# Window attention at the end of a four-layer kernel: scores of a quad of units on four row tiles, mixes behind the next quad's scores

## The edit

`scores` now computes a quad of units (four) in one call, each block on the four row tiles of 32 partitions in turn, into four PSUM banks, one for each unit; it waits until VectorE has read all four units of the quad before. `mix_up` does the two mixes of a quad in one call, placed behind the scores of the next quad. The exponentials are kept for a whole batch (`pt` has four pairs and not two). The bank of `od` is given up: the outputs of `turn_mixed` and `go_down` share the bank of `mix_t`, with waits for that. The orders of the engines are rearranged accordingly, and `turn_mixed` of a batch comes two batches behind it and not one.

```diff
@@ -3074,7 +3074,6 @@
     U = NB
     QUAD = 4
     LOWS = 8
-    LEAD = 4
     HB = NB // 2
     VP = WV + 32 - WD1 + 1
     LASTG = (GROUPS - 1) * GROUP
@@ -3092,16 +3091,17 @@
         w = mem.wa
         v = sb("v", [P, 2, NB, VP])
         low = mem.ctxt[:, :, :].rearrange("p c (l x n) -> p (c l) x n", l=LOWS // HC, x=QUAD)
-        pt = sb("pt", [P, 2, QUAD, 2, P])
+        pt = sb("pt", [P, U // 2, QUAD, 2, P])
         top = sb("top", [P, LOWS, QUAD])
         mt = sb("mt", [P, 2, QUAD * P])
         inv = sb("inv", [P, QUAD, 4])
         mixed = mem.tail.mixed
         by_token = sb("by_token", [P, 2, H])
         ot = sb("ot", [P, HC, P])
-        score = [bank(f"score{j}") for j in range(3)]
+        score = [bank(f"score{r}") for r in range(QUAD)]
         turned = [bank(f"turned{j}") for j in range(2)]
-        mix_t, back, od = bank("mix_t"), bank("back"), bank("od")
+        mix_t, back = bank("mix_t"), bank("back")
+        od = mix_t
 
         padded = Signal(ctx, nc, "wa_padded")
         made = signal("made", HC)
@@ -3142,19 +3142,12 @@
 
                 def batch(t, j, final=False):
                     for k in range(U):
-                        if k < U - LEAD:
-                            lower(t, j, k + LEAD)
-                        elif not final:
-                            lower(t, j + 1, k + LEAD - U)
-                        if k < HC and not final:
-                            spread(t, j + 1, k)
+                        lower(t, j, k)
+                        if k in (1, 3) and not final:
+                            spread(t, j + 1, k // 2)
 
                 pool.sem_inc(made.sem, HC)
-                for k in range(LEAD):
-                    lower(0, 0, k)
-                batch(0, 0)
-                batch(0, 1)
-                for t in range(1, B // 2 - 1):
+                for t in range(B // 2 - 1):
                     batch(t, 0)
                     batch(t, 1)
                 norm.root(pool, 0, 0, LASTG)
@@ -3166,17 +3159,16 @@
                 for s in (scored, turn, mixed_s, backed, turn_o, downed):
                     pe.sem_inc(s.sem, s.credit)
 
-                def scores(t, j, k):
-                    u, first = divmod(k, QUAD)
-                    if k == 0:
+                def scores(t, j, u):
+                    if u == 0:
                         pe.wait_ge(made.sem, made.at(t, HC * j + HC - 1))
                         pe.wait_ge(keyed.sem, keyed.at(t, 2 * j + 1))
-                    pe.wait_ge(biased.sem, biased.at(t, j * U + k - (1 if k == 0 else 2)))
+                    pe.wait_ge(biased.sem, biased.at(t, j * U + QUAD * u - 1))
                     for x in range(QUAD):
-                        for r in (first, first + 1):
+                        for r in range(QUAD):
                             kv_half, pair = divmod(r, 2)
                             rows = slice((2 * pair + kv_half) * 32, (2 * pair + kv_half + 1) * 32)
-                            last = pe.matmul(score[(QUAD * u + r) % 3][:, x * P:(x + 1) * P], w.qd[rows, j % 2, QUAD * u + x, :], w.keys[rows, j % 2, QUAD * u + x, :],
+                            last = pe.matmul(score[r][:, x * P:(x + 1) * P], w.qd[rows, j % 2, QUAD * u + x, :], w.keys[rows, j % 2, QUAD * u + x, :],
                                              start=True, stop=True)
                             if x == QUAD - 1:
                                 last.then_inc(scored.sem, 1)
@@ -3188,21 +3180,23 @@
                         last = pe.transpose(turned[k % 2][:, x * P:(x + 1) * P], low[:, k % LOWS, x, :], mem.ident[:, :])
                     last.then_inc(turn.sem, 1)
 
-                def mix_up(t, j, pair):
-                    u, kv_half = divmod(pair, 2)
-                    if pair == 0:
+                def mix_up(t, j, u):
+                    if u == 0:
                         pe.wait_ge(padded.sem, 1)
                         pe.wait_ge(v_read[j % 2].sem, (t + j // 2) * 32 + 32)
-                    if kv_half == 0:
-                        pe.wait_ge(mt_moved.sem, mt_moved.at(t, 2 * j + u - 1))
-                    pe.wait_ge(pt_moved.sem, pt_moved.at(t, j * U + 2 * pair + 1))
-                    for x in range(QUAD):
-                        columns = pt[:, pair % 2, x, :, :].rearrange("p j (c k q) -> p (j c) k q", c=2, q=QB)
-                        for k in range(4):
-                            head = kv_half * 4 + k
-                            last = pe.matmul(mix_t[32 * k:32 * k + 32, x * P + kv_half * 64:x * P + kv_half * 64 + 64],
-                                             v[:, j % 2, QUAD * u + x, head * WD1:head * WD1 + 32], columns[:, :, k, :], start=True, stop=True)
-                    last.then_inc(mixed_s.sem, 1)
+                        if 2 * t + j >= 2:
+                            pe.wait_ge(added.sem, added.at(t, j - 2))
+                    pe.wait_ge(mt_moved.sem, mt_moved.at(t, 2 * j + u - 1))
+                    for kv_half in range(2):
+                        pair = 2 * u + kv_half
+                        pe.wait_ge(pt_moved.sem, pt_moved.at(t, j * U + 2 * pair + 1))
+                        for x in range(QUAD):
+                            columns = pt[:, pair, x, :, :].rearrange("p j (c k q) -> p (j c) k q", c=2, q=QB)
+                            for k in range(4):
+                                head = kv_half * 4 + k
+                                last = pe.matmul(mix_t[32 * k:32 * k + 32, x * P + kv_half * 64:x * P + kv_half * 64 + 64],
+                                                 v[:, j % 2, QUAD * u + x, head * WD1:head * WD1 + 32], columns[:, :, k, :], start=True, stop=True)
+                        last.then_inc(mixed_s.sem, 1)
 
                 def turn_back(t, j, u):
                     pe.wait_ge(mt_moved.sem, mt_moved.at(t, 2 * j + u))
@@ -3211,9 +3205,9 @@
                         last = pe.transpose(back[:, x * P:(x + 1) * P], mt[:, u, x * P:(x + 1) * P], mem.ident[:, :])
                     last.then_inc(backed.sem, 1)
 
-                def turn_mixed(t, j):
+                def turn_mixed(t, j, moved):
                     pe.wait_ge(token_read[j % 2].sem, (t + j // 2) * 16 + 16)
-                    pe.wait_ge(added.sem, added.at(t, j - 1))
+                    pe.wait_ge(mt_moved.sem, mt_moved.at(t, moved))
                     for c in range(HC):
                         last = pe.transpose(od[:, c * P:(c + 1) * P], by_token[:, j % 2, c * P:(c + 1) * P], mem.ident[:, :])
                     last.then_inc(turn_o.sem, 1)
@@ -3225,28 +3219,29 @@
                     last.then_inc(downed.sem, 1)
 
                 def batch(t, j, before=2, final=False):
-                    for k in range(U):
-                        if k % 2 == 0:
-                            if k < U - LEAD:
-                                scores(t, j, k + LEAD)
-                            elif not final:
-                                scores(t, j + 1, k + LEAD - U)
-                        turn_probs(t, j, k)
-                        if k % 2 == 0 and k > 0:
-                            mix_up(t, j, k // 2 - 1)
-                        if k == 0 and before >= 1:
-                            mix_up(t, j - 1, U // 2 - 1)
-                        if k == 1 and before >= 2:
+                    for u in range(2):
+                        turn_probs(t, j, QUAD * u)
+                        turn_probs(t, j, QUAD * u + 1)
+                        if u == 0:
+                            scores(t, j, 1)
+                        elif not final:
+                            scores(t, j + 1, 0)
+                        if u == 1:
+                            mix_up(t, j, 0)
+                        elif before >= 1:
+                            mix_up(t, j - 1, 1)
+                        turn_probs(t, j, QUAD * u + 2)
+                        if u == 0 and before >= 2:
+                            turn_mixed(t, j - 2, 2 * (j - 1) + 1)
+                        turn_probs(t, j, QUAD * u + 3)
+                        if u == 1:
+                            turn_back(t, j, 0)
+                        elif before >= 1:
+                            turn_back(t, j - 1, 1)
+                        if u == 0 and before >= 2:
                             go_down(t, j - 2)
-                        if k == 2 and before >= 1:
-                            turn_back(t, j - 1, 1)
-                        if k == 6:
-                            turn_back(t, j, 0)
-                        if k == 7 and before >= 1:
-                            turn_mixed(t, j - 1)
-
-                for k in range(0, LEAD, 2):
-                    scores(0, 0, k)
+
+                scores(0, 0, 0)
                 batch(0, 0, before=0)
                 batch(0, 1, before=1)
                 for t in range(1, B // 2 - 1):
@@ -3255,7 +3250,8 @@
                 t = B // 2 - 1
                 batch(t, 0)
                 batch(t, 1, final=True)
-                mix_up(t, 1, U // 2 - 1)
+                mix_up(t, 1, 1)
```

(54 more changed lines are left out.)

## The computation

```python
q = heads(concat([ssm, x], -1) @ Wq, 32)          # 32 heads of width 8
k, v = heads(x @ Wk, 8), heads(x @ Wv, 8)         # 8 key heads, each shared by 4 query heads
sk, sv = heads(ssm @ Wsk, 8), heads(ssm @ Wsv, 8)
kcat, vcat = concat([rep(sk), rep(k)], 2), concat([rep(sv), rep(v)], 2)
scores = einsum('bhqd,bhkd->bhqk', q, kcat) / sqrt(8) + alibi      # T = 128
# a query sees the last 64 positions of the context and the last 32 of its own sequence
scores = where(mask, scores, -inf)
o = einsum('bhqk,bhkd->bhqd', softmax(scores), vcat)
out = merge_heads(o) @ Wo
```

## The kernel as it stood

| | us |
|---|---|
| median of 3 runs | 2065.53 |
| lowest, highest | 2063.44, 2075.02 |
| span of the profiled execution | 2074.5 |
| PE busy over the span | 1853.4 (89%) |
| DVE busy | 1266.8 (61%) |
| ACT busy | 1026.9 (50%) |
| POOL busy | 730.7 (35%) |

### One profiled run, no edit

One profiled execution on the slowest core, in us unless ns is written; L12 is line 12 of the kernel. 1 busy time (PEld: TensorE's weight loads), 2 busy tenths in 40 slices (PEclk: granted clock), 3 DMA queues, 4 the chain that ended last, 5 costly groups with the idle time before them and its releaser, 6 DMA issues. The chain is left out here.

```text
span 2074.5 us, 42486 instructions
## 1 busy us (share of the span) xinstructions
PE 1853.4 (89%) x12207; PEld 1251.6 (60%) x12216; DVE 1266.8 (61%) x4137; ACT 1026.9 (50%) x2698; POOL 730.7 (35%) x707
## 2 busy tenths in 40 slices
PE   7999999998999888878999989969978799999755
PEld 4677777775565566545666766735545557777533
DVE  6666666665777344656343334368979545656698
ACT  5555555553333443312444434348879524444586
POOL 3333333331000202566455555533300106676410
PEclk9999999999999898979999999989999898999998
DMA  8990000000000000253777776510010111211100
GB/s 305 283 274 1 0 0 0 0 1 0 0 0 0 1 1 33 76 197 120 170 162 169 169 155 136 92 59 2 2 64 1 64 43 26 42 39 36 43 18 24
DMA packets 145607, 145.55 MB, mean 70 GB/s; under 512 B 49376, under 2 KB 133568, under 8 KB 145344
## 3 DMA queue, kind: packets, MB, share of 16 engines
q1 hardware_dynamic: 122432, 113.81, 19.5%
q0 software_dynamic: 23040, 30.01, 8.2%
HBM read 137.12 MB, written 66.44 MB: 98 GB/s over the span
## 5 line engine op out<-in xcount | busy, mean ns | idle before, releaser
L1709 POOL DMA_INDIRECT expert_sums<-moe_rows_in,moe_to x128 | 198.2, 1549 | 158.7 <-DMA expert_sums<-moe_rows_in,moe_to 91.9
L1782 PE MATMUL moe_gate<-moe_places,moe_xt 128*128 x512 | 175.3, 465 | 3.4 <-issue 1.9
L3329 DVE CUSTOM_DVE_ANT_0 ctxt<-wa_score,early 128x128 f32<-128x128 f32 x512 | 114.2, 286 | 101.3 <-PE wa_score L3179 101.3
L1975 DVE COPY moe_ht_e<-moe_turned 128x256 f32<-128x256 f32 x128 | 54.4, 425 | 193.9 <-PE moe_turned L1790 192.5
L570 ACT ACTIVATE ga_prob<-ga_score,ga_neg_max 128x128 f32<-128x128 f32 x256 | 99.6, 390 | 125.7 <-DVE ga_neg_max L443 125.7
L3141 POOL TENSOR_TENSOR ctxt<-ctxt,wa_top 128x512 f32<-128x512 f32 x128 | 131.6, 1040 | 75.4 <-DVE wa_top L3329 75.4
L2065 POOL TENSOR_TENSOR ln_rstd<-ln_var,half 128x4 f32<-128x4 f32 (+1 forms) x16 | 21.5, 1346 | 362.1 <-DVE ln_var L2061 362.1
L190 POOL TENSOR_TENSOR ga_q_inv<-ga_q_sum,half 128x4 f32<-128x4 f32 x64 | 64.4, 1007 | 224.3 <-DVE ga_q_sum L426 224.3
L3278 ACT ACTIVATE wa_pt<-wa_turned 128x512 f32<-128x512 f32 x128 | 76.5, 598 | 129.7 <-PE wa_turned L3188 129.7
L325 PE MATMUL ga_summed<-ga_wo,ga_out_t 128*128 128x256 f32 x512 | 121.2, 380 | 0.7 <-ACT ga_out_t L578 0.7
L1782 PEld LDWEIGHTS moe_gate<-moe_places,moe_xt 128*128 128x128 f32 x512 | 90.5, 189 | 47.2 <-issue 12.1
(11 more groups left out here) (491 smaller groups left out, 4777.6 us busy)
## 6 DMA issues: line engine op xcount, KB each, us to landing
moe_places<-in_L_ffn_packed SPq DMA_DIRECT2D x128, 608.0 KB
slot_x<-zeros SPq DMA_DIRECT2D x24, 1076.0 KB, 16.3
moe_rows_in<-slot_x SPq DMA_DIRECT2D x128, 134.5 KB, 3.0
wa_v<-v_ctx SPq DMA_DIRECT2D x16, 180.0 KB, 3.1
early<-in_L_xattn_Wq SPq DMA_DIRECT2D x5, 512.0 KB, 7.8
x<-in_x SPq DMA_DIRECT2D x4, 512.0 KB, 9.6
ga_wo<-in_L_xattn_Wo SPq DMA_DIRECT2D x1, 2048.0 KB, 15.1
expert_sums<-zeros SPq DMA_DIRECT2D x2, 1024.0 KB, 8.4
```

What stands on the lines that cost most here:

```text
L1709: pool.indirect_dma_start(out=mem.sums[j % SUMS], out_offset=bass.IndirectOffsetOnAxis(ap=to[:, j:j + 1], axis=0), in_=y[:, j, :], in_offs ...
L1782: last = pe.matmul(both[j % 2][:, 0:2 * FE], xt[:, j % 2, c, :], packed[:, place, c * 2 * FE:(c + 1) * 2 * FE].rearrange("p a n -> p (a n) ...
L3329: ins = dve.tensor_tensor_reduce(unit[:, x, :], score[k % 3][:, x * P:(x + 1) * P], w.table[:, k, x, :], 1.0, NEVER, ALU.add, ALU.max, top ...
```

## A guess before measuring

TensorE was taken to bound the stage; 1.76 us per batch from scores on four row tiles and 0.1 us net from waits made 1.86 us, 30 us over 16 batches, giving 2036 us, range 2023 to 2060.

## Measured

The kernel now needs 2.5% less time.

| | before | after |
|---|---|---|
| median, us | 2069.80 (4 runs) | 2019.33 (4 runs) |
| lowest to highest | 2063.44 to 2075.02 | 2015.13 to 2021.76 |
| ratio, 95% interval | | 0.9751 (0.9722 to 0.978) |
| profiled span | 2074.5 | 2013.4 |
| first scores to the end of the kernel | 367.5 | 309.8 |

The kernel is 2.5% faster, 50 us in the medians. It shrank by 57.7 us. The first scores began at 1707.0 us before and at 1703.6 after, and between 1696 and 1708 in the traces of this study, though the program ahead of them is the same everywhere; so differences of a few us between whole kernels are not read as effects of an edit.

What follows compares the result with a forecast made beforehand.

Steps and rivals of the forecast that it cites:

- four row tiles: Scores calls on TensorE: if overlapping like four column tiles, a quad takes 1.3 us, removing 1.76 us per batch.
- the sum: TensorE's path per batch: 1.76 us from scores plus 0.1 us net from waits, 1.86 us, 30 us over 16.
- The rival of the prediction: Scores: four row tiles overlap no better than two, banks expose 0.5 us per batch; about 2074 us (slower: 0.08).
- the single set of banks: Scores' PSUM banks, part of the rival: having one set exposes about 0.5 us per batch.
- Waits: TensorE: some waits for VectorE go, others come for shared bank and quad handover; 0.1 us net gain per batch.
- The bank loop: Scores and VectorE's reading of their banks: 1.3 us plus 3.6, near 10 us for two quads, below TensorE's 12.8.
- opening and end: The first and last parts of the attention stage, claimed to gain nothing.

## Review

### Why the time fell by more than forecast

The main cause of the gain is that TensorE, which bounds the stage, needs 10.86 us for a batch where it needed 14.63, for the same products. Of these 3.77 us, 2.16 are the scores, now in two calls on four row tiles and not in four calls on two, about 1.2 are fewer changes of tile shape in the other calls, and 0.39 are waits. The forecast was 30 us off the kernel, with a time of 2036 us; the medians fell by 50, to 2019, below the range that was given. The direction and the bounding engine were right.

**The step that failed: the sum counted only the scores.** It let every other call keep its length. But TensorE pays for each change between its three tile shapes (32 rows by 128, 128 by 32, full), whichever calls do the work. Before, scores, transposes and mixes took turns, 16 changes a batch; after, mixes stand behind the scores and transposes come in a row, 6 changes. Two of the ten that went led into a scores call and are part of the 2.16 us. Away from the scores that is 8 changes, at 0.147 us each 1.2 us, and transposes, mixes and the rest were indeed 1.22 us a batch shorter: 19.5 us over 16 batches. The price was shown by an edit that alternated mixes with transposes (and put one pair of transposes a place later), 8 more changes a quad and no more work: the kernel took 2060.1 us and not 2019.3, and a transpose among the mixes 0.255 us and not 0.108. The sign was in the rows before: four transposes took 0.59 us between scores and mixes (1811.29 to 1811.88), against 0.43 where calls of the same shape stood on both sides (1815.80 to 1816.23). The Trainium skill, "TensorEngine Tiling (Array Packing)", section Tiling Modes (Key Properties), has it that changing the tiling mode, and not just the tile, drains TensorE. The trace agrees: 0.147 us a change here, while transposes of different kinds, all full shape, follow each other with nothing added (0.44 us for four, 1810.32 to 1810.76).

**Right in direction, mis-sized: four row tiles.** The prediction priced a quad's call at 1.3 us, from the mixes on four column tiles, for 1.76 us a batch. It took 1.10, for 2.16 a batch, 34.6 us in all. The 0.58 us of a mix, which the prediction doubled, holds a part that comes once a call: a mix of twice the records takes 1.03 us. Row tiles here are as good as separate arrays: 8 records on each tile took 1.09 us with two tiles at work and 1.10 with four. With two tiles at a time in the quad layout the call took 1.65 us, and with one 2.74, and the stretch from the first scores to the end of the kernel grew by 15.4 and 54 us. So not all of the 2.16 us is owed to the order over four tiles, to which the prediction put it down. Of the 1.08 us that a quad saves, that order gives 0.55. The other 0.53 came already with one call in place of two, two tiles at a time: what comes once a call is paid once (about 0.2 us), and the second pair of tiles starts about 0.35 us before the first is through.

**The rival of the prediction fell.** It said that two records of one product on one tile, in program order, would keep four tiles from overlapping better than two. The order is still that, and 12 records are under way with four tiles where 6 were with two. Nor did the single set of banks cost its 0.5 us a batch: between 1730 and 1880 us no idle time of TensorE's products is put down to the banks of the scores, and its weight loads wait 0.17 us a batch for them.

**Waits.** 0.1 us net a batch was counted, 0.39 came. The new wait for the shared bank is 0.22 us a batch and the one for GpSimd about 0.33; those that went were 0.54 us for VectorE and 0.40 for ScalarE. The bank loop and GpSimd stayed below TensorE, as forecast, but the slack is small: GpSimd is busy for 27.5 of 30 us.

**What the steady state promised and the kernel didn't get.** 3.77 us over 16 batches are 60.3; the stretch from the first scores to the end shrank by 57.7. One loss is a hole ahead of the last batches. Before, GpSimd ran four units ahead of the transposes and took the root of the norm's variances in that lead, after waiting 0.79 us for the variance. Now it has no such lead: it waits 4.76 us for the variance, which stands on VectorE behind work that needs GpSimd's own last unit, TensorE idles for 5.78 us, the granted clock from 1862 to 1868 us is 0.53 (for most of it TensorE's lower level, 1.2 GHz, and not 2.4), and eight transposes take 2.04 us and not 0.99, the scores call 1.83 and not 1.10. From the start of one scores call to the next are 11.5 us and not 4.9, with 0.7 more for the slow call: 7.3 us. With the root four units later the idle time is 2.1 us and the end of the kernel comes 3.2 us earlier. The loss of 7.3 us would leave 53.0 us of 60.3, and 57.7 were measured; most of the 4.7 us between them can be placed. Five times between 1860 and 1936 us TensorE waited, before the change, for the token-ordered mixes to come back from DRAM. Four of these waits lie between 1780 and 1930 us (total, times, longest):

```profile
PE wa_od L3218 <- DMA wa_by_token<-mixed: 1.3, 4, 0.5
```

The 13 batches from 1743.40 to 1936.35 us took 192.95 us and not 13 times 14.63, 2.8 us more. After the change, where these transposes come two batches behind, TensorE shows no such wait. About 2 us more were gained at the end: from the scores of the last batch's fifth unit to the end of the kernel it was 138.2 us before (from 1936.35) and 134.2 after (from 1879.16), 3.9 less, where half a steady batch is 1.9. The sum took opening and end as no gain. But the opening, to the scores of the third batch's fifth unit, went from 36.4 us (1707.04 to 1743.40) to 27.0 (1703.55 to 1730.52), which is 3.77 us a batch, as in the steady state. None of this was tested by an edit.

In all, for a batch: 0.4 us more from the scores, 1.2 from the changes of shape that weren't counted, 0.3 more from waits, which with the 1.86 us forecast make 3.77.

### To carry to other kernels

Where TensorE bounds and works in several tile shapes, count the changes of shape in its program order and price them (0.15 us here, against 0.43 us for four transposes): joining calls of one shape can be worth more than the waits that it costs. Products of few rows go into one call, on as many row tiles at once as there are banks for, alternated product by product; the call then costs what its longest tile costs. About half of what the scores saved here came with the joined call alone, on two tiles at a time. When a pipeline's lead is shortened, look for everything that was hidden in the lead, the one-off steps at the end of the loop first.

### What the hardware did that was not expected

- A scores call costs 0.20 us plus 0.1125 us for each record on its longest tile, for two tiles (1.09 us for 8 records each) and for four (1.10 for 8, 0.65 for 4).
- When one set of row tiles is followed by another of the same shape, the second starts about 0.35 us before the first is through: 1.65 us instead of 2.00 with two pairs of tiles, 2.74 instead of 3.80 with four single ones. A change of tile thus costs nothing that shows, where a change of shape costs 0.147 us.
- A hole of 2.1 us on TensorE was followed by half speed just as one of 5.8: eight transposes took 2.04 us in both, and the granted clock from 1862 to 1868 us was 0.83 with the short hole (1863.8 to 1865.95) and 0.53 with the long one (1859.8 to 1865.5).
